# A reciprocal square root moved from ScalarE to DVE, and two weight loads asked for before the rows, in a graph layer followed by a mixture of experts

**Profiler page.** How to read it: one execution, slowest core, us unless ns; L and a number is a source line. 1 busy time by engine, 2 the same in 40 slices (tenths; PEclk the granted TensorE clock), 3 DMA queues, 4 the chain that set the end, 5 groups by cost and what they waited for, 6 DMA issues and landing times.

```text
span 1688.8 us, 25309 instructions
## 1 busy us (share of the span) xinstructions
PE 1267.3 (75%) x6960; PEld 1089.2 (64%) x6960; DVE 939.3 (56%) x3001; ACT 728.3 (43%) x1924; POOL 1100.9 (65%) x1123
## 2 busy tenths in 40 slices
PE   5797776776669973699983598986588885789892
PEld 2576665665558862588872477875477774678792
DVE  7779997676635562455553455554455554454233
ACT  5640002554546551366552355653355553542230
POOL 5227787776777637777767777776777777733113
PEclk9985556788889976899996599998699988898996
DMA  9355984449478614788753688863688855766574
GB/s 326 132 150 171 362 276 129 128 126 325 125 233 250 205 65 118 231 256 248 241 147 125 180 254 255 242 205 124 179 250 255 249 169 151 238 205 198 183 246 124
DMA packets 213013, 340.86 MB, mean 202 GB/s; under 512 B 37852, under 2 KB 140707, under 8 KB 211467
## 3 DMA queue, kind: packets, MB, share of 16 engines
q1 hardware_dynamic: 152715, 189.64, 33.9%
q0 software_dynamic: 52608, 142.00, 30.0%
q10 hardware_dynamic: 7552, 7.60, 1.5%
HBM read 263.69 MB, written 81.83 MB: 205 GB/s over the span
## 4 chain that ended last, share of the span: by engine, by line
PE 32%; POOL 22%; DVE 18%; issue 12%; ACT 10%; DMA 4%; ACTq 1%; DVEq 0%; SPq 0%; POOLq 0%
POOL ring L431 14%; PE ps L841 9%; PE ps L779 9%; PE ps L828 8%; ACT keep L931 6%; POOL slot_inputs L465 5%; DVE work L1163 4%; DVE work L1159 3%; PE ps L733 3%; DMA ring<-h_rows,recs 2%; POOL work L479 2%; ACT L956 2%; DVE work L1156 1%; POOL keep L421 1%; ACT work L956 1%
## 5 line engine op out<-in xcount | busy, mean ns | idle before, releaser
L431 POOL DMA_INDIRECT ring<-h_rows,recs x801 | 781.8, 976 | 249.3 <-issue 236.4
L931 ACT ACTIVATE keep<-lockb,coef 128x128 f32<-128x128 f32 x882 | 349.9, 480 | 313.0 <-DVE coef L1224 312.9
L779 PE MATMUL ps<-ring,S 128*128 128x256 f32 x1674 | 425.5, 413 | 24.5 <-DVE S L1231 24.5
L779 PEld LDWEIGHTS ps<-ring,S 128*128 128x128 f32 x1674 | 345.1, 209 | 83.0 <-DVE S L1231 28.1
L1231 DVE SCALAR_TENSOR_TENSOR S<-iota_row,coef,keep 128x128 f32<-128x128 f32 x882 | 293.3, 351 | 86.0 <-ACT keep L931 58.5
L828 PE MATMUL ps<-work,big 128*128 128x128 f32 x2240 | 288.4, 285 | 6.7 <-DMA big<-in_L_ffn_W_dram 5.7
L841 PE MATMUL ps<-big,work 128*128 x1120 | 270.9, 385 | 25.0 <-ACT work L956 23.4
L828 PEld LDWEIGHTS ps<-work,big 128*128 128x128 f32 x2240 | 276.5, 201 | 7.9 <-DMA big<-in_L_ffn_W_dram 6.3
L841 PEld LDWEIGHTS ps<-big,work 128*128 128x128 f32 x1120 | 204.6, 193 | 52.9 <-issue 30.4
L956 ACT ACTIVATE work<-ps,param_cols 128x128 f32<-128x128 f32 x560 | 158.0, 370 | 167.4 <-PE ps L828 166.0
L1333 DVE TENSOR_TENSOR work<-ps,b_b 128x256 f32<-128x256 f32 x140 | 59.4, 424 | 304.7 <-PE ps L841 299.2
(11 more groups left out here) (208 smaller groups left out, 1109.4 us busy)
## 6 DMA issues: line engine op xcount, KB each, us to landing
big<-in_L_ffn_W_dram SPq DMA_DIRECT2D x140, 512.0 KB, 4.8
big<-slot_inputs SPq DMA_DIRECT2D x140, 128.0 KB
slot_outputs<-work SPq DMA_DIRECT2D x140, 128.0 KB
ring<-h_rows,recs POOLq DMA_INDIRECT x801
slot_inputs<-zeros SPq DMA_DIRECT2D x2, 3456.0 KB, 29.0
h_rows<-ring SPq DMA_DIRECT2D x7, 899.5 KB, 5.2
xw<-x_rows SPq DMA_DIRECT2D x49, 128.0 KB
x_rows<-xw SPq DMA_DIRECT2D x49, 128.0 KB, 4.2
```

Source lines behind the costliest of these rows:

```text
L431: g.indirect_dma_start(places[q][:, u, :], None, h_dram, bass.IndirectOffsetOnAxis(ap=idx[:, half * UN + u, 0:1], axis=0)).then_inc(gather ...
L779: pe.matmul(ps[:, w % 2, 0:D], S[:, t % NS, :], places[place_of[i]][:, u, 0:D], start=(c == 0), stop=(c == COLS - 1)).then_inc(messages_up, 1)
L931: act.activation(keep[:, i % 2, u, :], lockb[:, w % NLOCKB, :], ACT.Identity, scale=coef[:, i % 2, 5, u:u + 1], bias=coef[:, i % 2, 4, u:u ...
```

**Timings so far.**

| | before |
|---|---|
| median of three runs | 1689.78 us (1688.43 to 1691.18) |
| the profiled execution, and its span | 1690.58 us, 1688.8 us |
| TensorE matmul busy | 1267.3 us (75%) |
| DVE busy | 939.3 us (56%) |
| ScalarE busy | 728.3 us (43%) |
| GpSimd busy | 1100.9 us (65%) |
| ScalarE table loads ahead of the Sqrt of line 975, 500 to 1650 us | 32, 1283 ns each |
| ScalarE table loads ahead of the Gelu of line 956, 500 to 1650 us | 29, 1283 ns each |

**Task.**

```python
def _layernorm(x, axis=-1, eps=1e-05):
    m = jnp.mean(x, axis=axis, keepdims=True)
    v = jnp.var(x, axis=axis, keepdims=True)
    return (x - m) / jnp.sqrt(v + eps)
...
    # graph layer
    h = x @ W_eff.T
    msg = edge_weight[:, None] * h[src]
    msg = jnp.where(mask0[:, None], 0.0, msg)
    out = jax.ops.segment_sum(msg, dst, num_segments=n) + b
...
    # mixture of experts; it has a LayerNorm of its own ahead of gamma and beta
    xn = (x - mu) * jax.lax.rsqrt(var + EPS) * gamma + beta
    logits = jnp.einsum('bsd,de->bse', xn, Wr) + br
    top_vals, top_idx = jax.lax.top_k(logits, K)
    w = jax.nn.softmax(top_vals, axis=-1)
...
    for e in range(E):
        h = jax.nn.gelu(jnp.einsum('bsd,dh->bsh', xn, W1[e]) + b1[e], approximate=False)
        y_e = jnp.einsum('bsh,hd->bsd', h, W2[e]) + b2[e]
        y = y + y_e * w_full[..., e, None]
...
x = x + graph(_layernorm(x))
x = x + experts(_layernorm(x))
```

**Modification.** The square root and its reciprocal are worked out on DVE: a first guess by the integer shift of the number's bits, and three Newton steps, in the same place as the statistics; `scale_window` and two semaphores go. The window's `combine` on DVE, which stood between statistics and scale, now comes behind the scale. In `begin`, W1 of a group's first two tiles is asked for ahead of the wait for the scattered rows and of the first three loads of rows.

```diff
                 def begin(g):
+                    load_w1(g, 0)
+                    load_w1(g, 1)
                     sp.wait_ge(sent[g % 2], sent_by(g))
                     for j in range(3):
                         load_rows(g, j)
-                    load_w1(g, 0)
-                    load_w1(g, 1)
...
                     if i % 2 == 1 and i < PACKS:
-                        act.wait_ge(var2, i // 2 + 1)
-                        act.activation(sd2[:, :], mv2[:, 1:2], ACT.Sqrt, scale=1.0 + EPS, bias=eps_col[:, 1:2]
-                                       ).then_inc(std2, 1)
-                    if i % 2 == 1 and i < PACKS:
                         normalise(i // 2)
...
                     c(dve.bn_stats(stats2[:, :], at))
                     c(dve.bn_aggr(mv2[:, :], stats2[:, :]))
-                    dve.sem_inc(var2, 1)
-
-                def scale_window(w):
+
+                    v, y, t = (rsq[:, k:k + 1] for k in range(3))
+                    c(dve.tensor_scalar(v, mv2[:, 1:2], 1.0 + EPS, EPS * EPS, ALU.mult, ALU.add))
+                    c(dve.tensor_scalar(rsq_i[:, :], v.bitcast(I32), 1, None, ALU.arith_shift_right))
+                    c(dve.tensor_scalar(y.bitcast(I32), rsq_i[:, :], -1.0, HALF_EXPONENT, ALU.mult, ALU.add))
+                    for step in range(3):
+                        c(dve.scalar_tensor_tensor(t, y, v, y, ALU.mult, ALU.mult))
+                        c(dve.tensor_scalar(t, t, -0.5, 1.5, ALU.mult, ALU.add))
+                        if step < 2:
+                            c(dve.tensor_tensor(y, y, t, ALU.mult))
                     if w >= 2:
                         dve.wait_ge(normed2, w - 1)
-                    dve.wait_ge(std2, w + 1)
-                    c(dve.reciprocal(sc2[:, w % 2, 0:1], sd2[:, :]))
+                    c(dve.tensor_tensor(sc2[:, w % 2, 0:1], y, t, ALU.mult))
                     c(dve.scalar_tensor_tensor(sc2[:, w % 2, 1:2], mv2[:, 0:1], -1.0, sc2[:, w % 2, 0:1], ALU.mult, ALU.mult))
                     dve.sem_inc(scale2, 1)
...
                     for w in combine_in.get(i, ()):
                         combine(w)
-                    if i % 2 == 1 and i < PACKS:
-                        scale_window(i // 2)
```

More of the change, by code:

```diff
@@ L16 @@
 BIG = 65536.0
+HALF_EXPONENT = float(0x5f3759df)
 SAMPLE = 16
@@ L275, in gnn_moe_kernel @@
         sd1 = sb("sd1", [P, WINDOWS])
-        eps_col = sb("eps_col", [P, 2])
+        eps_col = sb("eps_col", [P, 1])
         colsq = sb("colsq", [P, KC, QUADS])
@@ L286, in gnn_moe_kernel @@
         sc2 = sb("sc2", [P, 2, 2])
-        sd2 = sb("sd2", [P, 1])
+        rsq = sb("rsq", [P, 3])
+        rsq_i = sb("rsq_i", [P, 1], I32)
         iota_e = sb("iota_e", [P, GMAX, EXPERTS])
@@ L338, in gnn_moe_kernel @@
         coef_ready, keep_ready, S_ready, messages_up = sem("coef_ready"), sem("keep_ready"), sem("S_ready"), sem("messages_up")
-        var2, std2 = sem("var2"), sem("std2")
         summed, scale2, normed2, turned2, xT2_saved, logits_up = (sem("summed"), sem("scale2"), sem("normed2"), sem("turned2"),
@@ L402, in _ @@
                 g.memset(eps_col[:, 0:1], EPS)
-                g.memset(eps_col[:, 1:2], EPS * EPS)
                 g.memset(sentinel[:, :, :], 0.0).then_inc(filled, 1)
```

**Effect.** The kernel now needs 2.8% more time.

The changed kernel takes 1738.33 us (median of four runs, 1735.94 to 1740.07) against 1690.48 us for the kernel before in the same session: ratio 1.0283, 95% interval 1.0271 to 1.0295. It is slower by some 48 us, where 8 had been forecast.

What follows compares the result with a forecast made beforehand. Between about 490 and 1510 us, GpSimd's gathers and the TensorE-DVE-ScalarE loop were taken to limit by turns. Some 15 loop-limited windows at 0.85 us, about 12 us, 8 after absorption, W1 about zero: 1697.5 us, range 1684 to 1708.

Steps and rivals of the forecast that it cites:

- Thirteen column operations: Variance to scale on DVE: 13 dependent operations take about 2.6 us instead of 0.85 through ScalarE, 1.75 us more.
- ScalarE's vanished gelu load: Gelu's 1.28 us table load delays the next gelu; without it TensorE's 0.90 us wait per window vanishes.
- Sqrt's load: Sqrt's table load runs while ScalarE would wait for the variance, so removing it gives nothing back.
- 0.85 us a window is the net: Loop-limited windows: 1.75 us longer on DVE less 0.90 us of vanished gelu wait, 0.85 us later each.
- Some 15 windows between 490 and 1510 us: Windows limited by the loop before the last gathers; elsewhere gathers absorb the extra, except through GpSimd's waits at group changes.
- The price of a longer wait is the wait: At TensorE's wait for the normalised window, its following work slips by just the full 1.75 us.
- about 12 us, of which 8 remain: Some 15 loop-limited windows lose about 12 us in all; some is absorbed, so 8 is taken.
- W1 ahead of the rows: Before the last group, a 3.16 us W1 wait against rows queued behind 1 MB of weights: about zero, ±3 us.
- The strongest way to the other side: DVE chain hides, ScalarE returns 0.9 us in 10 windows, W1 3 us: 1678 us; faster by over 0.2%: 0.19.

**Why the prediction was wrong.**

The forecast was 1697.5 us, 1684 to 1708, slower likelier than not; it measured 1738.33. The direction was right and the size was not: 48 us were lost where 8 had been forecast. The main cause of the 48 us is the lengthened chain of small dependent DVE operations between a window's variance and its normalisation. With the three Newton steps left out (the scale is then only a first guess), and the rest of the move to DVE kept, the kernel took 1675.5 us; with them, 1741.8 us, beside 1691.0 us before, all three with the rows asked for ahead of the weights. The chain cost in three places: some 20 us in windows that the prediction had left out, 16 to 19 us through a lower TensorE clock from window 12 on, which its sum did not have, and some 14 us where it had looked.

- *Thirteen column operations cost about 2.6 us where the way through ScalarE took 0.85.* Right: 2.67 us. In the expert windows TensorE's wait for the normalised window went from 0.9 to 1.0 us to 2.73, close to the 1.75 us more that were forecast.
- *ScalarE's vanished gelu load gives 0.90 us a window back, Sqrt's load nothing, and 0.85 us a window is the net.* Right in kind: the wait for gelu is gone, and an expert window at full clock takes 26.3 us where it took 25.7. With the steps left out, so that the DVE chain was about as short as before, such a window took 24.7 us: the move without the steps was worth 1.0 us there. No run separates the two loads. The Trainium skill, "ScalarE: Activation LUTs", section "What ACT_TABLE_LOAD costs", gives 1283 ns for a load and about as much again for a drain. The trace agrees with the load (1283 ns in the mean) but shows no drain in this loop: in the kernel before, the copy ahead ended at 772.15 us, the load ran from 772.17 to 773.45 and gelu began at 773.46.
- *Some 15 windows between 490 and 1510 us are limited by the loop from TensorE through DVE and ScalarE back; elsewhere the gathers limit and swallow the extra.* This step failed first: the windows before 490 us were put at nothing. Most of them took 14.2 to 15.9 us, while 18 gathers, as many as a window needs, take GpSimd 22.5 us (0.95 us and 0.30 us of issue each). So GpSimd had filled the ring ahead, and the loop set the pace. These windows had no gelu load to give back and went to about 17 us each. In one that went from 14.2 to 17.2 us, 1.9 us are the longer chain and 1.1 us slower products, at a clock of 0.80 instead of 0.88. With the square root left on ScalarE in those eleven windows alone, the loss fell from 3.0% to 1.8%. Only part of the delay was swallowed: with the rows asked for first, as before the change, the last of these windows was normalised 22.7 us late and the next one 15.2. The rest stayed, as GpSimd itself had waited for a free place in the ring, 23.2 us where it had been 5.6, and started everything behind it later. That GpSimd is almost never idle was read as its being the limit, but here it was busy because it worked ahead, and once the ring was full its consumer paced it.
- *The price of a longer wait is the wait.* This step failed second, and it stood in the sum unsaid: matmul times were taken over unchanged. When TensorE had waited 2.7 us or a little more, the product behind it took 2.8 to 3.6 us instead of 1.95 in 9 of 24 expert windows (in 14 of 24 with the rows asked for first). The granted clock in one such stretch was 0.58, close to the lower of its two levels, 1.2 of 2.4 GHz; in the kernel before, waits of 0.9 to 1.9 us had left it at 1.00. Eight useless products put into that wait from window 12 on made the kernel 18.5 us faster (1741.8 to 1723.3 us, both with the rows asked for first). The Trainium skill, "TensorE: Matmul & The Clock Gate", section "HAM oscillation — how this bites in real kernels", describes this in another kernel: waits between short bursts of matmuls bring the clock back to half, and each burst then starts cold. The trace agrees in the nine windows whose clock fell, with 3.55 for 1.95 us in one of them, and not in the other fifteen. Why some windows with the same wait keep their clock is open.
- *The chain's own cost in the expert windows is about 12 us, of which 8 remain.* With the square root on ScalarE in the early windows and the useless products in the wait, so without the other two parts, the kernel was still some 14 us slower than before. So the 12 us were nearly right, in part by luck: nine windows that had taken 25.7 us lost 0.6 to 0.7 each, not 0.85, which gives under 6 of the 14 us, and the rest was lost in windows of other kinds. The 8 were too low.
- *W1 ahead of the rows comes to about zero.* Right: alone it took 1690.6 us beside 1691.0. The weights no longer arrive late, but the rows queue behind them, and TensorE's wait for rows before the last group went from 3.2 to about 8 us.
- *The strongest way to the other side, 1678 us.* It needed a DVE chain that hides, and this one did not. With the steps left out, and W1 behind the rows, the kernel took 1675.5 us. That is 15.5 us gained without any help from W1, where this way had 9 us for the loads and 3 for W1: near in the sum, but not term by term.

**What to carry to other kernels.**

An operation moved off an engine to save a table load is paid for by its latency on the chain between the engines, not by its busy time: count the dependent small operations, here 0.2 us each, and set them against the exposed part of the load alone. Before counting where a loop limits, look at the period of one step against the producer's own rate in each stretch, from the first step on. A producer that is busy because it is ahead by a ring does not set the pace there, and what the loop loses reaches it at the next full ring or in-order wait. And a wait on TensorE can cost more than its length: compare the duration of the same matmuls behind the wait, not only the wait.

**What the runs showed of the hardware that was not expected.**

A wait of 2.7 us or a little more between products was followed by a fall of the granted clock in many, not all, of the expert windows (9 of 24 in the changed kernel, 14 of 24 with the rows asked for ahead of W1). Waits of 0.9 to 1.9 us in the kernel before were not; with only W1 moved, one wait of 1.91 us was (3.29 us for the product of 1.95). In the changed kernel windows at a mean clock of 0.94 took 27.7 to 28.1 us, their like at 1.00 took 26.3. With the wait filled by products that nothing reads, the product behind it took 1.95 us in all 24, and windows of this kind took 26.3 to 26.4 us.
